# Self-attention divides head outputs instead of probabilities by the softmax sums, with the TensorE work per 256 queries regrouped

## The edit

VectorE no longer multiplies probabilities. The four reciprocals of a row are widened to 64 columns each (`recip_widen`), transposed on TensorE (`turn_recip`, two 128x128 transposes per group), copied from PSUM to `of_query`, and the 128x256 output of a group is multiplied by them in PSUM (`o_scale`) before it is split into its high and low parts. The copies of the transposes, all on ScalarE before, go partly to VectorE: two of four in k=0, one of four in k=3. The row maximum takes two banks at a time, which is why the four score banks are one PSUM tensor. Probabilities have six slots instead of four. On TensorE the four score tiles of a group are one run, the transposes of the group before come behind them in two halves with projections between, and its value products end the iteration, one group behind rather than two in k=0. All of layer 0's value projections are issued in the first group. The context work of k=0 moves from the projection bank to bank 5. Cut to its core:

```diff
+TURNED_BY = {0: ["act", "dve", "act", "dve"], 3: ["act", "dve", "act", "act"]}
+PROB_SLOTS = 6
...
 # TensorE
             def turn(g, i):
 
-                pe.wait_ge(z.probs, 4 * g + i + 1)
...
-                if 4 * g + i > 1:
-                    pe.wait_ge(z.probs_t, 4 * g + i - 1)
+                n = 4 * g + i
+                pe.wait_ge(z.exp, n + 1)
+                if i >= 2:
+                    pe.wait_ge(z.probs_t[TURNED_BY[k][i - 2]], turned_so_far(k, g, i - 2))
+                elif i == 0 and g:
+                    pe.wait_ge(z.of_query, g)
...
+            def turn_recip(g):
+
+                pe.wait_ge(z.recip_wide, g + 1)
+                pe.wait_ge(z.probs_t[TURNED_BY[k][2]], turned_so_far(k, g, 2))
+                for pair in range(2):
+                    of_heads = recips_wide[:, g % 2, 2 * pair:2 * pair + 2, :]
+                    ins = pe.transpose(bank[TURN_BANKS[0]][:, pair * P:pair * P + P],
+                                       of_heads.rearrange("p h d -> p (h d)"), ident[:, :])
+                ins.then_inc(z.recip_turned, 1)
...
+            for g in range(last + 1):
+                s, a = divmod(g, per)
+                score(g)
+                if g == 0 and k == 0:
+                    values()
+                if g:
+                    turn(g - 1, 0)
+                    turn(g - 1, 1)
+                if k == 0 and s + 1 < HP and g:
+                    if a == 0:
+                        next_k(s + 1, (0, 1, 2))
+                    else:
+                        next_q(s + 1)
+                if k == 3 and s + 2 < HP:
+                    next_q(s + 2)
...
+                if g:
+                    turn(g - 1, 2)
+                    turn(g - 1, 3)
+                if k == 0 and s + 1 < HP and a == 0 and g:
+                    next_k(s + 1, (3, 4, 5))
+                if k == 3 and s + 2 < HP:
+                    next_k(s + 2)
+                if g:
+                    turn_recip(g - 1)
+                if k == 0 and a == 1:
+                    pe.wait_ge(z.probs_t[TURNED_BY[k][3]], turned_so_far(k, g - 1, 3))
+                    beside(s)
+                if g:
+                    weigh(g - 1)
...
 # ScalarE
+            for g in range(HP * per):
+                s, a = divmod(g, per)
+                if g >= 2:
+                    o_high(g - 2)
...
+                exp(g, 0)
+                if g:
+                    turned_out(g - 1, 0)
...
+                exp(g, 1)
...
+                if g:
+                    turned_out(g - 1, 2)
...
+                exp(g, 2)
...
+                if k == 3 and g:
+                    turned_out(g - 1, 3)
+                    recip_out(g - 1)
+                exp(g, 3)
...
 # VectorE
+        def o_scale(k, g):
...
+            dve.tensor_tensor(bank[self_o_bank(k, g)][:, at], bank[self_o_bank(k, g)][:, at],
+                              of_query[:, g % 2, :], ALU.mult).then_inc(z.o_scaled, 1)
...
-            def normalise(g, i):
-                n = 4 * g + i
-                dve.wait_ge(z.recip, n // 2 + 1)
-                dve.tensor_scalar(probs[:, i, :], probs[:, i, :], recips[:, n % 8:n % 8 + 1], None,
-                                  ALU.mult).then_inc(z.probs, 1)
...
+            def row_max(g, pair):
+                n = 4 * g + 2 * pair
+                dve.wait_ge(z.scores, 2 * g + pair + 1)
+                dve.tensor_reduce(neg_max[:, n % 8:n % 8 + 2], score_banks[:, 2 * pair:2 * pair + 2, :],
+                                  AX.X, ALU.max, negate=True).then_inc(z.neg_max, 1)
...
+            def recip_widen(g):
...
+                dve.tensor_copy(recips_wide[:, g % 2, :, :],
+                                recips[:, n:n + 4].unsqueeze(2).to_broadcast([P, 4, DH]))\
+                    .then_inc(z.recip_wide, 1)
...
+            for g in range(HP * per):
+                s, a = divmod(g, per)
+                if g >= 2:
+                    o_scale(k, g - 2)
+                row_max(g, 0)
+                row_max(g, 1)
+                if g:
+                    turned_out(g - 1, 1)
+                if k == 3 and 0 < s < HP - 1:
+                    q_low(k, s + 1, None)
+                if k == 3 and s + 2 < HP:
+                    q_cos(s + 2)
+                if k == 0 and a == 1 and s + 1 < HP:
+                    q_low(k, s + 1, PROJ_BANK)
+                if g >= 2:
+                    o_low(k, g - 2)
+                if k == 0 and g:
+                    turned_out(g - 1, 3)
+                if k == 3 and s + 1 < HP:
+                    k_low(k, s + 1, None)
...
+                if k == 0 and g:
+                    recip_out(g - 1)
+                if k == 3 and s + 2 < HP:
+                    k_cos(s + 2)
...
+                recip(g)
+                if k == 0 and a == 0 and s + 1 < HP:
+                    k_low(k, s + 1, PROJ_BANK)
+                recip_widen(g)
```

More of the change, by code:

```diff
@@ L66, with turned_so_far @@
 NORMALISES = {1: ["pool"] * HP, 4: ["pool", "pool", "pool", "dve"]}
+TURNED_BY = {0: ["act", "dve", "act", "dve"], 3: ["act", "dve", "act", "act"]}
+PROB_SLOTS = 6
+def turned_so_far(k, g, i):
+    by = TURNED_BY[k]
+    return g * by.count(by[i]) + number(by, i)
 def number(engines, g):
@@ L81, in self_o_bank @@
 def self_o_bank(k, g):
-    return PROJ_BANK if k == 0 and g == 2 * HP - 2 else O_BANK
+    if k == 0:
+        return PROJ_BANK if g == 2 * HP - 1 else O_BANK
+    return 0 if g == HP - 1 else O_BANK
 def cross_o_bank(k, g):
@@ L142, in build @@
     k_swapped = sb("k_swapped", [P, HP, P])
-    bank = [ctx.enter_context(nc.psum_tensor(f"bank{i}", [P, 512], F32)) for i in range(8)]
+    score_banks = ctx.enter_context(nc.psum_tensor("score_banks", [P, 4, 512], F32))
+    bank = [score_banks[:, i, :] for i in range(4)]
+    bank += [ctx.enter_context(nc.psum_tensor(f"bank{i}", [P, 512], F32))[:, :] for i in range(4, 8)]
     def q_parts(par, nq):
@@ L536, in _, with mm_parts @@
         PRODUCTS = ((0, 0), (1, 0), (0, 1))
-        def mm_parts(to, weights, acts, low_done, acts_turned=False, begins=True, ends=True):
+        def mm_parts(to, weights, acts, low_done, acts_turned=False, begins=True, ends=True,
+                     only=None):
             steps = [(kt, w, y) for w, y in PRODUCTS for kt in range(len(weights))]
             for n, (kt, w, y) in enumerate(steps):
+                if only and n not in only:
+                    continue
                 if n == 2 * len(weights):
@@ L616, in self_attention @@
             z, nq, per = sig[k], QUERIES[k], QUERIES[k] // HALF
[L618 to L636, removed]
@@ L638, in turn, with score @@
-            def turn(g, i):
-                pe.wait_ge(z.probs, 4 * g + i + 1)
-                if k == 0 and g == 0:
-                    pe.wait_ge(z.v, 3)
-                if 4 * g + i > 1:
-                    pe.wait_ge(z.probs_t, 4 * g + i - 1)
+            last = HP * per - 1
+            def score(g):
+                s, a = divmod(g, per)
+                if a == 0:
+                    pe.wait_ge(z.q_high, s + 1)
+                    pe.wait_ge(z.k_high, s + 1)
+                for pair in range(2):
+                    if g:
+                        pe.wait_ge(z.exp, 4 * (g - 1) + 2 * pair + 2)
+                    elif k == 3:
+                        pe.wait_ge(z.v, 2 * TT - 2 + 2 * pair)
+                    it = 2 * a + pair
+                    for j, (lo, hi) in enumerate(((0, 0), (0, 1), (1, 0))):
+                        if j == 1 and pair == 0 and a == 0:
+                            pe.wait_ge(z.q, s + 1)
+                        if j == 2 and pair == 0 and a == 0:
+                            pe.wait_ge(z.k, s + 1)
+                        for head in range(2):
+                            r = slice(DH * head, DH * head + DH)
+                            ins = mm(bank[SCORE_BANKS[2 * pair + head]][:, :],
+                                     q_parts(s % 2, nq)[hi][r, it * P:it * P + P],
+                                     k_parts(s % 2)[lo][r, :], start=(j == 0), stop=(j == 2))
+                    ins.then_inc(z.scores, 1)
@@ new lines, in turn @@
+            def turn(g, i):
+                n = 4 * g + i
[4 more added lines that the diff above has]
+                    pe.wait_ge(z.of_query, g)
+                elif i == 1 and g:
+                    pe.wait_ge(z.probs_t[TURNED_BY[k][3]], turned_so_far(k, g - 1, 3))
+                if k == 0 and g == 0 and i < 2:
+                    pe.wait_ge(z.v, 5 + i)
+                if k == 0 and i == 1 and g % 2:
+                    beside_read(g // 2)
@@ L650, in weigh @@
             def weigh(g):
                 at = tokens(g % per)
-                pe.wait_ge(z.probs_t, 4 * (g + 1))
+                for e in ("act", "dve"):
+                    pe.wait_ge(z.probs_t[e], (g + 1) * TURNED_BY[k].count(e))
+                if g and self_o_bank(k, g) == O_BANK:
+                    pe.wait_ge(z.inner, g)
+                elif k == 0 and g == 0:
```

(89 more changed lines are left out.)

242 lines of the change are left out of this document (101 added, 141 removed).

## What the kernel has to compute

```python
def _attn(x, ctx, Wq, Wk, Wv, Wo, bo, heads):
    q = (x @ Wq).reshape(b, n, heads, -1)      # b, 512, 16, 64
    k = (ctx @ Wk).reshape(b, j, heads, -1)    # ctx is x here: j = 512
    v = (ctx @ Wv).reshape(b, j, heads, -1)
    sim = jnp.einsum('bihd,bjhd->bhij', q, k) * scale
    attn = jax.nn.softmax(sim, axis=-1)
    out = jnp.einsum('bhij,bjhd->bihd', attn, v).reshape(b, n, -1)
    return out @ Wo + bo
```

## Where the time went without the edit

| | before |
|---|---|
| median of 3 runs | 438.84 us |
| span of the profiled execution, slowest core (all: 430.4 to 433.5) | 433.5 us |
| TensorE matmul busy (PE) | 376.1 us, 87% |
| VectorE busy (DVE) | 324.8 us, 75% |
| ScalarE busy (ACT) | 231.9 us, 54% |
| GpSimd busy (POOL) | 195.8 us, 45% |
| chain that ended last, by engine | PE 52%, DVE 28%, ACT 12%, issue 5% |
| chain, by line | PE L548 30%, DVE L1540 9%, PE L658 7%, ACT L1147 7% |

### Its profile

The page is one execution under the profiler, slowest core; times in us unless marked ns, Lnnn a source line. Parts: engine busy times, 40 slices in busy tenths (PEclk is TensorE's granted clock), DMA queues, the critical chain, the costliest instruction groups (busy, mean ns, idle before and its releaser), DMA issues.

```text
span 433.5 us, 6974 instructions; the slowest of 8 cores (430.4 to 433.5 us)
## 1 busy us (share of the span) xinstructions
PE 376.1 (87%) x2603; PEld 298.2 (69%) x2603; DVE 324.8 (75%) x619; ACT 231.9 (54%) x513; POOL 195.8 (45%) x157
## 2 busy tenths in 40 slices
PE   1797999998895899999999799997688889969977
PEld 1675666675553557899999698874456557768867
DVE  3687487888898965476855998569999995469663
ACT  2455667665864365358536325235667776403353
POOL 3694700203089800248732555566557742332540
PEclk9899999999998869999999999999999998989989
DMA  7931002104243300003300415010101211020000
GB/s 195 292 106 50 2 8 66 48 2 121 55 160 129 115 32 2 0 2 102 118 2 2 121 50 186 10 48 2 48 2 48 84 63 50 2 97 2 0 0 26
DMA packets 8831, 26.51 MB, mean 61 GB/s; under 512 B 1216, under 2 KB 2528, under 8 KB 8800
## 3 DMA queue, kind: packets, MB, share of 16 engines
q1 hardware_dynamic: 8512, 25.87, 18.8%
q10 hardware_dynamic: 288, 0.21, 0.3%
HBM read 25.82 MB, written 0.26 MB: 60 GB/s over the span
## 4 chain that ended last, share of the span: by engine, by line
PE 52%; DVE 28%; ACT 12%; issue 5%; DMA 1%; POOL 1%; SPq 0%; DVEq 0%
PE bank L548 30%; DVE probs L1540 9%; PE bank L658 7%; ACT probs L1147 7%; PE bank L646 5%; PE bank L632 4%; DVE neg_max L1527 4%; ACT probs_t_or_rot L1154 2%; PE bank L893 2%; DMA stage<-ada_w_dram 1%; DVE qk_or_ff_low L1493 1%; DVE h_low L1381 1%; ACT qk_or_ff_high L1120 1%; DVE ada_sums L1401 1%; DVE qk_or_ff_low L1485 1%
## 5 line engine op out<-in xcount | busy, mean ns | idle before, releaser
L1147 ACT ACTIVATE probs<-bank,neg_max 128x512 f32<-128x512 f32 x96 | 65.5, 696 | 31.7 <-DVE neg_max L1527 31.7
L1540 DVE TENSOR_SCALAR probs<-probs,recips 128x512 f32<-128x512 f32 x96 | 79.0, 865 | 1.7
L1527 DVE TENSOR_REDUCE neg_max<-bank 128x1 f32<-128x512 f32 x96 | 61.8, 680 | 8.9 <-PE bank L632 8.6
L1154 ACT ACTIVATE probs_t_or_rot<-bank 128x512 f32<-128x512 f32 x96 | 52.5, 600 | 16.4 <-PE bank L646 16.4
L646 PE MATMUL bank<-ident,probs 128*128 128x128 f32 x384 | 54.5, 283 | 5.5 <-DVE probs L1540 5.5
L646 PEld LDWEIGHTS bank<-ident,probs 128*128 128x128 f32 x384 | 42.0, 143 | 25.0 <-issue 15.0
L548 PE MATMUL bank<-h_high,qk_or_ff_high 128*128 128x256 f32 (+1 forms) x150 | 39.7, 348 | 19.4 <-issue 11.0
L658 PE MATMUL bank<-probs_t_or_rot,v_or_q 128*64 128x256 f32 x384 | 50.0, 405 | 1.9 <-ACT probs_t_or_rot L1154 1.6
L658 PEld LDWEIGHTS bank<-probs_t_or_rot,v_or_q 128*64 128x64 f32 x384 | 27.9, 143 | 21.1 <-issue 11.7
L434 POOL TENSOR_TENSOR rstd<-mv,eps 128x1 f32<-128x1 f32 x20 | 4.3, 215 | 82.7 <-DVE mv L1352 82.6
L548 PEld LDWEIGHTS bank<-h_high,qk_or_ff_high 128*128 128x128 f32 x150 | 24.8, 203 | 24.4 <-issue 14.2
(11 more groups left out here) (137 smaller groups left out, 840.7 us busy)
## 6 DMA issues: line engine op xcount, KB each, us to landing
stage<-w_out_dram SPq DMA_DIRECT2D x12, 512.0 KB, 3.2
stage<-w_qk_dram SPq DMA_DIRECT2D x7, 512.0 KB, 4.6
stage<-w_ff_dram SPq DMA_DIRECT2D x6, 512.0 KB, 3.5
stage<-ada_w_dram SPq DMA_DIRECT2D x5, 512.0 KB, 4.1
stage<-w_v_dram SPq DMA_DIRECT2D x4, 512.0 KB, 6.5
stage<-w_xq_dram SPq DMA_DIRECT2D x4, 512.0 KB, 3.6
stage<-ctx_k_dram SPq DMA_DIRECT2D x4, 384.0 KB, 3.6
stage<-ctx_v_dram SPq DMA_DIRECT2D x4, 384.0 KB, 4.9
```

Of the source, the lines that this page charges most:

```text
L1147: act.activation(probs[:, i, :], bank[SCORE_BANKS[i]][:, :], ACT.Exp, bias=neg_max[:, n % 8:n % 8 + 1], scale=1.0, accum_out=sums[:, n % 8 ...
L1154: act.activation(probs_t(nq)[:, i % 2, :, it * P:it * P + P], bank[TURN_BANKS[i % 2]][:, :].rearrange("p (j i) -> p j i", j=JT), ACT.Copy) ...
L1527: dve.tensor_reduce(neg_max[:, n % 8:n % 8 + 1], bank[SCORE_BANKS[i]][:, :], AX.X, ALU.max, negate=True).then_inc(z.neg_max, 1)
L1540: dve.tensor_scalar(probs[:, i, :], probs[:, i, :], recips[:, n % 8:n % 8 + 1], None, ALU.mult).then_inc(z.probs, 1)
```

## A guess before measuring

TensorE was taken to bound the first self-attention stage's middle, VectorE its late part and the second stage. Some 8 us plus 3 to 5, less about 2 for new waits, made about 10 us of gain: 428 us, range 415 to 441.

## Timing with the edit

New time over old: 1.0057, so slower.

The changed kernel took 440.96 us (median of 20 runs), the kernel before 437.80 us (20 runs). The ratio is 1.0057, interval 1.0031 to 1.0084: half a per cent slower. In some executions the cores of one die ran at a lower clock and took longer; the ratios, and all times from here on, leave these out (the changed kernel's median is then 440.47 us, the other one's stays). The forecast was 428 us.

A forecast was written before the change was run, and what follows sets the result against it.

The forecast's parts named there:

- What bounds the late part of the first stage: Late first self-attention stage: VectorE bounds, multiplications stretch beside GpSimd; some 8 us of idle time and low clock return.
- I count the TensorE-bound middle as even: Clean middle of the first self-attention stage: TensorE, busy 19.25 of 20 us, is the bound; no net change expected.
- about 2 us for new waits: Value products directly behind the copies they need bring some waits back; about 2 us taken off the gain.
- fewer changes between kinds of matmul: On TensorE, the change removes changes between kinds of matmul; no separate size given.
- VectorE's new work: Copies out of PSUM, outputs' scaling and small pieces on VectorE: some 50 us, replacing 79 us of multiplications.
- the reciprocal transposes: TensorE gains 48 transposes, 271 ns each alone and about half that pipelined: near 6 us.
- 3 to 5 us over its length should return: Second self-attention stage: VectorE bounds, TensorE idles 3.2 of 20 us; 3 to 5 us of this return.
- The way to the other side: Transpose-copy-value-product chain and fixed-order VectorE copies stall TensorE 0.8 us in 24 groups: 19 us, 446 us; slower: chance 0.13.
- the gain on the other side of the sum: Net gain forecast from the loaded stretches of both self-attention stages, after new waits: about 10 us.

## Afterwards

### Why the prediction was wrong

**The main cause.** The change has two parts, and they cancel. Dividing head outputs instead of probabilities, with the old order of the loop otherwise kept, took the kernel from 437.8 to 421.4 us (ratio 0.9617). The regrouping around it (the order on TensorE, and with it copies on VectorE, paired row maxima, more probability slots and moved context work) took it back to 440.5. The arithmetic of the two is the same; what differs is TensorE's idle time, 4.2 and 5.0 us in the two self-attention stages of the first and 16.1 and 13.4 us in the changed kernel, as much as in the kernel before (14.6 and 11.9), only at other waits. Without any division the same comparison gives 403.4 us in the old order and 437.7 in the new one. So the new order has a length of its own: the division adds 18.0 us to the old order and 2.7 to the new. That the result lies within 3 us of the kernel before is chance, a gain of 16 us against a loss of 19.

**What bounds the late part of the first stage: right.** The prediction said that the multiplications stretch there beside GpSimd and that about 8 us of idle time and low clock would return. From the first exponential of group 10 to that of group 14 the kernel before took 43.2 us and the changed one 33.8 (differences of the cores' median starts): 9.4 us returned, and on the slowest core the granted clock stayed at 1.00, 2.4 GHz. With the division moved alone, in the old order, it is 33.9 as well, so this gain belongs to the division and not to the regrouping.

**"I count the TensorE-bound middle as even": the step that failed**, and with it the term of about 2 us for new waits. Where TensorE is the bound, the prediction set the added reciprocal transposes against fewer changes between kinds of matmul and expected no change. From group 2 to group 10 the kernel before took 66.6 us and the changed one 70.7; with the division moved alone it was 67.2, so "even" would have held without the regrouping. From group 14 to the end of the stage it was 29.1 against 35.4. So 10.4 us of the first stage were lost where the sum had about 2 us for new waits in the whole kernel; with 9.4 us back in the late part and 2.4 us at the beginning (group 2 starts at 46.2 instead of 48.6), 1.4 us of gain are left. The prediction added up TensorE's instructions and took fewer changes between kinds of matmul as a gain. That gain is there: without any division TensorE is busy 143.5 us of the first stage in the new order and 146.5 in the old. But the old loop had hidden the time that ScalarE and VectorE take behind the interleaved halves. Four scores in one run need all four banks at once, so the exponentials of a group have to end before the next group's scores. With only the run of scores added to the old order with divided outputs, the kernel went from 421.4 to 443.0 us, and TensorE waited 10.2 us for banks that exponentials still held. The changed kernel shows no such wait; there each of ScalarE's copies stands behind an exponential, and TensorE waits at the copies of transposes instead: 11.3 us between 40 and 150 us of its span. That the run of scores is what makes these copies late is argued, not shown. Two smaller terms were low too: VectorE's new work came to 56 us (79.0 us of multiplications gone, 22.9 us less busy) where the estimate was 50, and the reciprocal transposes took 0.38 us a group, 9 us in 24 groups, where the sum had 6.

**"3 to 5 us over its length should return" in the second stage: wrong.** The prediction took VectorE for the bound there and expected part of TensorE's idle time back from a lighter VectorE. The stage took 84.4 us before and 84.5 after, but 76.0 with the old order and divided outputs: the division's new place gave back 8.4 us there, more than forecast, and the regrouping took all of it. The chain of waits of the changed kernel, one pass of the loop in the second stage (start, us, what):

```profile
324.03 2.25 DVE neg_max L1591 x2
326.29 0.60 DVE probs_t_or_rot L1611
326.88 0.65 DVE qk_or_ff_low L1540
...
327.62 0.36 DVE probs_t_or_rot L1565
327.99 0.44 DVE probs_t_or_rot L1566
...
328.47 1.67 PE bank L571 x6
...
330.17 0.63 DVE probs_t_or_rot L1555
330.80 0.72 DVE probs_t_or_rot L1557
331.51 0.15 DVE recips L1598
...
331.68 0.04 DVE recips_wide L1604
331.72 1.24 issue
332.96 0.42 DVE bank L1574
333.38 2.25 DVE neg_max L1591 x2
```

It closes on itself after 9.35 us (333.38 - 324.03), through VectorE's queue and the key projection on TensorE (L571), which shares a bank with the query projection and waits for its rotation (L1565, L1566). The other pieces are row maxima (L1591), the copy of a transpose (L1611), the split of the query (L1540), the rotation of the key (L1555, L1557), the reciprocals (L1598), their widening (L1604) and the scaling of outputs (L1574). The 1.24 us marked "issue" are the rest of the widening: it took 1.1 to 1.4 us in the first six of the stage's eight passes, 1.35 in this one, beside a GpSimd instruction, and 0.29 us in the last two. So some 1.1 us of the pass shown is stretching, of the kind that the multiplications had. It is not the cause by itself: without any division, and so without widening, the stage in the new order still took 83.3 us, with the key projection's wait at 9.1 instead of 6.9 us. The run of scores by itself cost only 0.8 us there (76.8 against 76.0, in the old order).

The Trainium skill, "PSUM — Partial Sum Buffer", section "Engine vs sequencer instructions", says that ScalarE, VectorE and GpSimd work their queues strictly first in, first out. The runs agree: with one ScalarE copy moved ahead of an exponential, the wait of 4.8 us (first stage, mean of the cores) in front of the third transpose fell to 0.7, and the fourth then waited 4.0 us for VectorE's copy, which stands behind two row maxima.

**The way to the other side** that the prediction named, stalls from transpose through copy to value product, was the right mechanism in the first stage, where 13.5 of 17.0 us of TensorE's waits are for those copies (mean of the cores); in the second the largest wait is the key projection's, 6.9 us. Its price of 0.8 us in each of 24 groups makes 19 us, and the regrouping cost 19.1 (440.5 - 421.4); TensorE idles 20.3 us more in the two stages of the changed kernel than with the division moved alone, 0.85 us a group. The time that the prediction gave for it, 446 us, is a slip: its own terms, 19 against 10, give 447 to 448. That is still above the measured time, because the gain on the other side of the sum was too small: the division moved alone gained 16.4 us (437.8 to 421.4), not 10. One reason is that the queries' and keys' low parts had queued behind the multiplications: TensorE waited 8.0 us for them in the kernel before (20 to 180 us, mean of the cores) and 3.1 us with the division moved.

**What stays open.** No single part, undone in the changed kernel (440.5), gave back more than a fraction of the 19 us: scores split again took 448.8 us, products moved behind the next scores 442.3, VectorE's queue reordered 441.1; one copy moved ahead on ScalarE took 437.0 and all copies on ScalarE 436.4, each from two runs, so that a gain of 3 to 4 us is neither shown nor excluded. Each moved the wait. That points to several chains of about the same length that close the loop. That the run of scores suffices to lose the gain is shown from the old order only; what the paired row maxima, the copies on VectorE, the slots and the moved context work cost there was not run; and how much of the second stage's 8.5 us (84.5 against 76.0) belongs to the shared bank and how much to VectorE's longer queue was not separated.

### What to carry to other kernels

Change what is computed and the order of the loop in separate steps, and time each: here the first was worth 3.8% and the second took all of it. Before putting like instructions into one run, ask which buffers the run needs free at once and which engine frees them last; on an engine that already shows no idle time the saved changes between runs were 3 us, the lost overlap 18.7 (first stage, without division). If undoing one part of a slow order only moves the wait, several chains probably close the loop, and the next test is to add single parts to the fast order.

### What the runs showed of the hardware that was not expected

The new VectorE work is not free of the stretching that the multiplications had. Two instructions of the changed kernel (ns min/median/max, first and last start):

```profile
L1604 DVE COPY recips_wide<-recips x24: 282/650/2358, 29.9 to 368.4; 128x256 f32<-128x256 f32 x24
```

```profile
L1591 DVE TENSOR_REDUCE neg_max<-score_banks x48: 1203/1214/1225, 20.2 to 363.3; 128x2 f32<-128x1024 f32 x48
```

The widening of the reciprocals, SBUF to SBUF, took up to 2358 ns, as much as one GpSimd instruction beside it (129.01 to 131.37 us of the span, GpSimd's 128.86 to 131.22); the row maximum, which reads PSUM, stayed within 22 ns over the whole span. The Trainium skill, "SBUF — State Buffer", section "Who interferes with whom", has copies and scalar multiplications among the VectorE instructions that can, depending on their operands, be blocked by GpSimd for the length of an instruction, and reductions among those that never are on this chip; these rows agree.

With 0.9 and 4.2 us of idle TensorE in the first stage (old order, without division and with divided outputs) the median core spent no time at half clock (1.2 GHz) there, in the kernel before 13.7 us. That is part of why removing the multiplications was worth more than their own waits: by an estimate, 13.7 us at half clock cost up to 6.9 us of full-speed work (half of 13.7).
